# Mixture of experts in a decoder: scatter finished expert tiles to token order, or gather them at the end

### What does this kernel compute?

```
def _L1_ffn_ref(x, gate_w, w_gate, w_up, w_down, sw_gate, sw_up, sw_down, expert_bias):
    E, K, D, F = 16, 2, 256, 176
    def _swiglu(x, wg, wu, wd):
        return jax.nn.silu(x @ wg.T) * (x @ wu.T) @ wd.T
    logits = flat @ gate_w.T
    probs = jax.nn.softmax(logits, axis=-1)
    _, top_idx = jax.lax.top_k(logits + expert_bias, K)
    top_w = jnp.take_along_axis(probs, top_idx, axis=-1)
    top_w = top_w / jnp.sum(top_w, axis=-1, keepdims=True)
    combine = jnp.sum(jax.nn.one_hot(top_idx, E, dtype=flat.dtype) * top_w[..., None], axis=1)
    for e in range(E):
        out = out + combine[:, e:e + 1] * _swiglu(flat, w_gate[e], w_up[e], w_down[e])
    out = out + _swiglu(flat, sw_gate, sw_up, sw_down)
    return out.reshape(b, s, d)
...
x = _layernorm(x + _L0_attn_ref(...)); x = _layernorm(x + _L0_xattn_ref(...)); x = _layernorm(x + _L0_ffn_ref(...))
x = _layernorm(x + _L1_attn_ref(...)); x = _layernorm(x + _L1_xattn_ref(...))
x = _layernorm(x + _L1_ffn_ref(...))
```

### Which lines change?

`route_and_send` puts routing, row scatter and the whole shared expert into one block: the shared expert's lap 0 stands inside the routing, and GpSimd begins the scatter when the places are ready. The rows live in `XS`, twice for each token (once for each expert), each with two more columns: the slot of token and expert in the final order, and the weight. Both travel with the row to `sorted_rows`. The expert loop scales a finished tile by the weight column in the ScalarE copy that it had, and stores it by an indirect DMA to the slots in column D; padding rows have a slot in a part of `expert_out` that nobody reads. It has eight row buffers (four before), four output buffers (two) and is unrolled by eight (four). The last stage loads `expert_out` densely, from SyncE; GpSimd adds the two halves, and VectorE adds the shared expert's result. The zeroing of `sorted_rows` is followed by a DMA that writes the padding's slots, one word for each row. Weights and semaphores of earlier stages are laid out anew.

```diff
-            eng.tensor_copy(self.c.X[:, bass.ds(2 * D * b.n, 2 * D)],
-                            self.rows[b.par][:, :, :].rearrange("p t d -> p (t d)")).then_inc(self.pool_scale, chain.one())
+            for dst, src in self.keeps(b):
+                eng.tensor_copy(dst, src).then_inc(self.pool_scale, chain.one())
...
+
+    def keeps(self, b):
+
+        rows = self.rows[b.par][:, :, :]
+        if self.twice:
+            return [(self.c.XS[:, bass.ds(2 * b.n, 2), k, 0:D], rows) for k in range(KE)]
+        return [(self.c.X[:, bass.ds(2 * D * b.n, 2 * D)], rows.rearrange("p t d -> p (t d)"))]
...
             @block.gpsimd
             def _(eng):
+                eng.tensor_copy(c.XS[:, :, :, D].rearrange("p t k -> p (t k)").bitcast(U32), c.slot_of[:, :]).then_inc(c.pool_const, 1)
...
+                    residual=(residual[:, :, :], lambda eng, b: eng.wait_ge(pool_res, b.count(1, 1))), twice=True)
...
-def route_experts(c):
+ROW = D + 2
+DUMP = KE * B * S
+HELD = 8
+
+
+def route_and_send(c):
 
     nc = c.nc
     with ExitStack() as stack:
         c.stack = stack
         bank_l, bank_r, bank_n = c.psum("re_l", (P, TILES, E)), c.psum("re_r", (P, TILES, E)), c.psum("re_n", (P, E))
+        c.shared.place("se")
+        shared = c.shared
...
                     eng.max_index(best_i[:, t, :], best[:, t, :], biased[:, t, :]).then_inc(dve_route, chain.one())
                 eng.wait_ge(dve_route, chain.so_far())
                 eng.tensor_copy(best_f[:, :, :], best_i[:, :, 0:KE]).then_inc(dve_route, chain.one())
+                shared.hide(eng, Lap(0))
                 eng.wait_ge(dve_route, chain.so_far())
...
-                eng.tensor_tensor(c.row_weights[:, :].rearrange("p (t k) -> p t k", k=KE), w[:, :, :],
+                eng.tensor_tensor(c.XS[:, :, :, D + 1], w[:, :, :],
                                   w_inv[:, :].unsqueeze(2).broadcast_to([P, TILES, KE]), ALU.mult).then_inc(dve_route, chain.one())
...
                 eng.scalar_tensor_tensor(place[:, :], starts[:, :], float(P), ranks[:, :], ALU.mult, ALU.add).then_inc(dve_route, chain.one())
                 eng.wait_ge(dve_route, chain.so_far())
                 eng.tensor_copy(c.places[:, :], place[:, :]).then_inc(dve_route, chain.one())
+                PLACES_READY[0] = chain.k
+                shared.keep(eng, Lap(0))
+                shared.hide(eng, Lap(1))
 
                 eng.tensor_tensor(done[:, :, :], end[:, :].unsqueeze(1).broadcast_to([P, MTILES, E]),
                                   c.iota[:, 0:MTILES].unsqueeze(2).broadcast_to([P, MTILES, E]), ALU.is_le).then_inc(dve_route, chain.one())
@@ -2016,13 +2040,29 @@
                 eng.tensor_reduce(expert[:, :], done[:, :, :], AX.X, ALU.add).then_inc(dve_route, chain.one())
                 eng.wait_ge(dve_route, chain.so_far())
                 eng.tensor_scalar(c.tile_expert[:, :], expert[:, :], float(E - 1), None, ALU.min).then_inc(dve_route, chain.one())
+                for b in range(2, B):
+                    shared.keep(eng, Lap(b - 1))
+                    shared.hide(eng, Lap(b))
+                shared.keep(eng, Lap(B - 1))
                 eng.wait_ge(dve_route, chain.so_far())
+
+            @block.gpsimd
+            def _(eng):
+                eng.wait_ge(c.in_mixture, 32)
+                eng.wait_ge(c.pool_const, 3)
+                eng.wait_ge(dve_route, PLACES_READY[0])
+                for s in range(SLOTS_E):
+                    eng.indirect_dma_start(c.d_sorted, bass.IndirectOffsetOnAxis(ap=c.places[:, s:s + 1], axis=0),
+                                           c.XS[:, s // KE, s % KE, :], None).then_inc(sent, 16)
+                eng.wait_ge(sent, 16 * SLOTS_E)
 
             @block.tensor
             def _(eng):
                 for t in range(TILES):
                     last = eng.transpose(bank_l[:, t, :], c.logits_t[:, t * P:(t + 1) * P], c.ident[0:E, 0:E])
                 last.then_inc(pe, 1)
+                shared.up(eng, Lap(0))
+                shared.down(eng, Lap(0))
                 eng.wait_ge(dve_route, BOTH_READY[0])
 
                 eng.matmul(bank_r[:, :, :], c.below_b[:, :], both[:, TILES:, :], start=True, stop=False)
@@ -2032,11 +2072,19 @@
                 for t in range(TILES):
                     last = eng.matmul(bank_n[:, :], c.ones_b[:, :], both[:, TILES + t, :], start=t == 0, stop=t == TILES - 1)
                 last.then_inc(pe, 1)
+                shared.up(eng, Lap(1))
+                for b in range(2, B):
+                    shared.up(eng, Lap(b))
+                    shared.down(eng, Lap(b - 1))
+                shared.down(eng, Lap(B - 1))
...
             @block.scalar
             def _(eng):
+                shared.silu(eng, Lap(0))
                 eng.wait_ge(dve_route, EXP_READY[0])
                 eng.activation(exps[:, :, :], less[:, :, :], ACT.Exp).then_inc(act_exps, 1)
+                for b in range(1, B):
+                    shared.silu(eng, Lap(b))
...
@@ -2095,38 +2143,7 @@
         eng.wait_ge(self.pe_y, b.count(1, 1))
         at = bass.ds(2 * D * b.n, 2 * D)
         eng.tensor_tensor(self.c.with_shared[:, at].rearrange("p (t d) -> p t d", t=2), self.bank_y[b.par][:, :, :],
-                          self.c.X[:, at].rearrange("p (t d) -> p t d", t=2), ALU.add).then_inc(self.dve_y, 1)
-
-
-def scatter(c):
-
-
-    nc = c.nc
-    with ExitStack() as stack:
-        c.stack = stack
-        c.shared.place("sc")
-        sent = c.sem("sc_rows_sent")
-        with nc.Block() as block:
-            @block.gpsimd
-            def _(eng):
-                eng.wait_ge(c.in_mixture, 32)
-                for s in range(SLOTS_E):
-                    t = s // KE
-                    eng.indirect_dma_start(c.d_sorted, bass.IndirectOffsetOnAxis(ap=c.places[:, s:s + 1], axis=0),
-                                           c.X[:, t * D:(t + 1) * D], None).then_inc(sent, 16)
-                eng.wait_ge(sent, 16 * SLOTS_E)
...
+                          self.c.XS[:, 2 * b.n:2 * b.n + 2, 0, 0:D], ALU.add).then_inc(self.dve_y, 1)
...
         bank_h = [c.psum(f"ex_h{p}", (P, 2, P)) for p in range(2)]
         bank_y = [c.psum(f"ex_y{p}", (P, D)) for p in range(2)]
-        rows = [c.sb(f"ex_rows{q}", [P, D]) for q in range(AHEAD)]
+        rows = [c.sb(f"ex_rows{q}", [P, ROW]) for q in range(HELD)]
         x_t = [c.sb(f"ex_x_t{p}", [P, DC, P]) for p in range(2)]
         act = [c.sb(f"ex_act{p}", [P, F]) for p in range(2)]
         hidden = [c.sb(f"ex_hidden{p}", [P, FP]) for p in range(2)]
         hidden_t = [c.sb(f"ex_hidden_t{p}", [P, 2, P]) for p in range(2)]
-        y = [c.sb(f"ex_y_sb{p}", [P, D]) for p in range(2)]
-        loaded = [c.sem(f"ex_loaded{q}") for q in range(AHEAD)]
-        kept = c.sems("ex_kept")
+        y = [c.sb(f"ex_y_sb{q}", [P, D]) for q in range(AHEAD)]
+        loaded = [c.sem(f"ex_loaded{q}") for q in range(HELD)]
+        kept = [c.sem(f"ex_kept{q}") for q in range(HELD)]
         pe_x, act_x, pe_u, act_u, dve_h = (c.sem("ex_" + n) for n in ("pe_x", "act_x", "pe_u", "act_u", "dve_h"))
         pe_h, dve_ht, pe_y, act_y = (c.sem("ex_" + n) for n in ("pe_h", "dve_ht", "pe_y", "act_y"))
         dve_init = c.sem("ex_dve_init")
@@ -2155,21 +2172,24 @@
             def _(eng):
                 def load(n):
 
-                    if n.past(AHEAD):
-                        eng.wait_ge(pe_x, n.back(AHEAD).count(1, 1))
-                    eng.dma_start(rows[n.low % AHEAD][:, :], c.d_sorted[bass.ds(P * n.n, P), :]
-                                  ).then_inc(loaded[n.low % AHEAD], 16)
-                laps(eng, [(load, (0,))], AHEAD, MTILES, AHEAD)
+                    if n.past(HELD):
+                        eng.wait_ge(kept[n.low % HELD], n.back(HELD).landed(1, HELD))
+                    eng.dma_start(rows[n.low % HELD][:, :], c.d_sorted[bass.ds(P * n.n, P), :]
+                                  ).then_inc(loaded[n.low % HELD], 16)
+                laps(eng, [(load, (0,))], HELD, MTILES, HELD)
 
             @block.gpsimd
             def _(eng):
 
                 def store(n):
                     eng.wait_ge(act_y, n.count(1, 1))
-                    eng.dma_start(c.d_expert_out[bass.ds(P * n.n, P), :], y[n.par][:, :]).then_inc(kept[n.par], 16)
-                laps(eng, [(store, (0,))], 2, MTILES)
-                for p in range(2):
-                    eng.wait_ge(kept[p], 16 * (MTILES // 2))
+                    apart(c, eng)
+                    eng.indirect_dma_start(c.d_expert_out, bass.IndirectOffsetOnAxis(
+                        ap=rows[n.low % HELD][:, D:D + 1].bitcast(U32), axis=0), y[n.low % AHEAD][:, :], None
+                        ).then_inc(kept[n.low % HELD], 16)
+                laps(eng, [(store, (0,))], HELD, MTILES, HELD)
+                for q in range(HELD):
+                    eng.wait_ge(kept[q], 16 * (MTILES // HELD))
 
             @block.tensor
             def _(eng):
@@ -2177,11 +2197,11 @@
                 eng.wait_ge(c.in_w7, 16)
 
```

(141 more changed lines are left out.)

40 lines of the change are left out of this document (17 added, 23 removed).

### Where does the old version spend its time?

The page is one execution under the profiler, slowest core; times in us unless marked ns, Lnnn a source line. Parts: engine busy times, 40 slices in busy tenths (PEclk is TensorE's granted clock), DMA queues, the critical chain, the costliest instruction groups (busy, mean ns, idle before and its releaser), DMA issues. The chain is left out here.

```text
span 1253.0 us, 16682 instructions
## 1 busy us (share of the span) xinstructions
PE 967.4 (77%) x4832; PEld 702.3 (56%) x4833; DVE 624.7 (50%) x1493; ACT 359.3 (29%) x745; POOL 265.6 (21%) x352
## 2 busy tenths in 40 slices
PE   7357788868998799999998996667775567989840
PEld 6224454446776677787777674344543455656530
DVE  5546767732333475555552354576774522222245
ACT  4214344432332322222221121333431102333300
POOL 7000001001111022211211023112321361111166
PEclk9669999988999899999999998789897688999975
DMA  7665522100000000000000900000000322222124
GB/s 260 186 190 145 158 76 63 40 1 13 11 9 2 1 1 1 1 1 1 0 1 10 377 25 0 0 1 1 1 1 16 157 97 80 87 81 87 63 80 126
DMA packets 43288, 76.73 MB, mean 61 GB/s; under 512 B 6880, under 2 KB 34400, under 8 KB 41824
## 3 DMA queue, kind: packets, MB, share of 16 engines
q1 hardware_dynamic: 37856, 61.34, 15.6%
q0 software_dynamic: 5376, 14.69, 3.5%
HBM read 50.71 MB, written 25.17 MB: 61 GB/s over the span
## 5 line engine op out<-in xcount | busy, mean ns | idle before, releaser
L1071 PE MATMUL ff_u<-XT,pack 128*128 128x256 f32 (+1 forms) x640 | 147.1, 383 | 17.4 <-DVE ff_hidden L1257 16.6
L1071 PEld LDWEIGHTS ff_u<-XT,pack 128*128 128x128 f32 x640 | 118.6, 190 | 42.2 <-DVE ff_hidden L1257 26.1
L214 POOL TENSOR_SCALAR n_spread<-n_moments 128x2 f32<-128x2 f32 x40 | 8.8, 219 | 506.8 <-DVE n_moments L188 506.8
L597 DVE TENSOR_REDUCE at_neg_max<-at_row 128x2 f32<-128x512 f32 x128 | 80.2, 682 | 52.6 <-PE at_row L465 51.4
L564 ACT ACTIVATE at_probs<-at_col 128x1024 f32<-128x1024 f32 x64 | 65.5, 1024 | 64.6 <-PE at_col L479 64.5
L1094 PE MATMUL ff_y<-pack,ff_hidden 128*128 128x256 f32 x368 | 81.1, 380 | 1.9 <-DVE ff_hidden L1264 1.9
L1130 ACT ACTIVATE ff_act<-ff_u 128x256 f32<-128x256 f32 (+1 forms) x80 | 33.9, 427 | 169.2 <-PE ff_u L1071 169.1
L465 PE MATMUL at_row<-ks,qs 96*128 96x256 bf16 x256 | 50.1, 301 | 40.8 <-PEq L311 18.8
L1094 PEld LDWEIGHTS ff_y<-pack,ff_hidden 128*128 128x128 f32 x368 | 69.2, 190 | 11.7 <-DVE ff_hidden L1264 2.7
L2203 PE MATMUL ex_u<-pack,ex_x_t 128*128 x192 | 70.3, 489 | 0.0
L1257 DVE TENSOR_TENSOR ff_hidden<-ff_act,ff_u 128x256 f32<-128x256 f32 x64 | 26.7, 418 | 75.9 <-ACT ff_act L1130 75.7
(11 more groups left out here) (290 smaller groups left out, 1970.1 us busy)
## 6 DMA issues: line engine op xcount, KB each, us to landing
pack<-in_pack SPq DMA_DIRECT2D x1, 6424.0 KB, 19.0
sorted_rows<-zeros SPq DMA_DIRECT2D x1, 6144.0 KB, 36.2
ex_rows<-sorted_rows SPq DMA_DIRECT2D x48, 128.0 KB, 2.1
expert_out<-ex_y_sb POOLq DMA_DIRECT2D x48, 128.0 KB, 2.1
pack<-in_pack SPq DMA_DIRECT2D x4, 1088.0 KB, 13.6
m_down<-in_pack SPq DMA_DIRECT2D x1, 4096.0 KB, 12.8
pack<-in_pack SPq DMA_DIRECT2D x3, 1024.0 KB, 10.5
parts_q<-ph_parts_q SPq DMA_DIRECT2D x8, 384.0 KB, 2.9
```

The source lines that it names most:

```text
L597: eng.tensor_reduce(neg_max[:, t, G * g + 2 * pair:G * g + 2 * pair + 2], bank_row[:, 2 * pair:2 * pair + 2, :], AX.X, ALU.max, negate=Tru ...
L1071: last = eng.matmul(bank_u[u % 2][:, w, :], weights[:, i, col:col + P], c.XT[:, bass.ds(i * B * S + S * b.n, S)], start=i == 0, stop=i == ...
```

### How fast was the old version?

| | us |
|---|---|
| median of the runs | 1254.39 |
| span of the profiled execution | 1253.0 |
| busy: TensorE, VectorE, ScalarE, GpSimd | 967.4, 624.7, 359.3, 265.6 |
| routing, first logits transposed to places ready | 969.4 to 986.5 |
| row scatter, first issue to last | 989.93 to 1029.42 |
| first issue of a row load of the expert loop | 1034.92 |
| stores of the expert loop, first to last issue | 1045.43 to 1190.45 |
| last stage, first gather issued to last normalisation done | 1197.65 to 1250.4 |

### What happened to the run time?

The edit saved 1.8% of the run time.

The changed kernel takes 1230.98 us, the median of 4 runs (1230.15 to 1234.77), against 1254.58 for the kernel before: a ratio of 0.9818, with a 95% interval of 0.9804 to 0.9832. The profiled execution has a span of 1228.2 us (1253.0 before). So the time fell by 1.8%, clear of the noise; 1.7% was forecast.

The account below looks back on a forecast made before the run. From the routing on: row scatter by GpSimd's issues, expert loop bound by TensorE, last stage bound by GpSimd's gathers. Sum: 1254.4 - 23 (last stage) + 2 (later scatter and stores) = 1233 us, range 1226 to 1241.

Parts of the forecast that it names:

- The last stage: Last stage, bound by GpSimd's 32 gathers: dense loads make it 29 to 30 us instead of 52.7, a gain of 23.
- a loss of 2: Routing and expert loop: the scatter starts about 1 us later and the last stores land perhaps 1 us later.
- The rival: Last stage, posed with a follow-up: gain came from shared expert's quarter and weighting leaving; no chance given.
- The indirect stores in the loop: Expert loop: indirect issues of 0.97 us replace direct ones of 0.54, fit in 3.09 a tile; length kept.
- The strongest way to slower: Expert loop: slow indirect stores exhaust eight row buffers, 3.7 us a tile, 29 us more, 1262 us; slower overall 0.03.
- The routing: Routing chain: lap 0 delays the places by 4 us, the removed block boundary returns 3.4; scatter about 1 us later.
- Laps 2 to 7 of the shared expert: Beside the row scatter: the seven laps after lap 0 take 5.2 us each and end before the scatter does.
- The rounded attention: Stage before the routing: the prediction, which starts from the routing, had no term or size for it.
- a later end of the last stores: End of the expert loop: the last stores land perhaps 1 us later.

### Why was the prediction right, and which terms of it were not?

The prediction was 1233 us (1226 to 1241), by a gain of 23 us in the last stage and a loss of 2; the kernel took 1230.98 against 1254.58 before. The main cause, the last stage, was forecast as it came; that the total lies within 2 us of the forecast is partly luck, because three smaller terms were wrong by 7.3, 5.1 and 3.7 us and mostly cancelled.

**The last stage: right, and the main cause.** The step was that the last stage was paced by GpSimd issuing 32 gathers at 1.25 to 1.3 us, and that the expert loop, bound by TensorE, has room for the same kind of issue. (The prediction put the 6.2 us of a batch down to four gathers alone; they take 5.2 of it, and GpSimd's scaling the other 1.0.) From the first fetch to the end of the span the last stage went from 55.4 to 31.5 us, which is 23.8 of the 24.8 us by which the profiled span shrank. With the gathers alone put back into the changed kernel (and the loop's stores direct) it took 54.9 us and the kernel 1256.84 us, as slow as the kernel before. The rival, that the gain came from the shared expert's quarter leaving that stage, fell: moved alone in the kernel before it left the time at 1254.24 us. In the changed kernel VectorE's batches start (1221.99 - 1201.71) / 7 = 2.90 us apart (2.8 was forecast, from the durations of VectorE's and GpSimd's work), and the stage lasts 28.9 us from its first load to its last normalisation (29 to 30 was forecast).

**The indirect stores in the loop: right that they are free, wrong that the loop keeps its length.** The expected price was none, because 0.97 us of issue fits in 3.1 us a tile. GpSimd still idles 110.3 us there, and the loop with direct stores was no shorter (152.0 against 150.4 us). The strongest way to slower, tiles of 3.7 us because the eight row buffers run out, did not happen. But the loop got 5.1 us shorter, which the prediction had at nothing: it did not price the turn of the loop, where TensorE runs out of unrolled tiles and goes back to the loop's start. The timeline of TensorE in the changed kernel, around one turn (start and length in us):

```profile
1105.36 0.41 PE L2204 MATMUL ex_x<-const,ex_rows 128*128 128x128 f32 x2
...
1108.23 0.41 PE L2204 MATMUL ex_x<-const,ex_rows 128*128 128x128 f32 x2
...
1111.98 0.41 PE L2204 MATMUL ex_x<-const,ex_rows 128*128 128x128 f32 x2 [0.97 <-issue]
...
1115.11 0.41 PE L2204 MATMUL ex_x<-const,ex_rows 128*128 128x128 f32 x2 [0.38 <-issue]
...
1117.99 0.41 PE L2204 MATMUL ex_x<-const,ex_rows 128*128 128x128 f32 x2
```

A tile takes 2.87 to 2.89 us, but 3.75 and 3.13 at a turn, which is 1.1 us more. The kernel before turns every four tiles, 11 times instead of 5, with 3.5 and about 3.0 us where its other tiles take 2.9 to 3.1, so about 0.7 us a turn. Unrolling the kernel before by eight took 3.0 us off its loop (152.5 us).

The other 2.1 us seem to have two parts. The changed kernel with the gathers put back has the same unrolling, row buffers and output buffers, and its loop takes 152.0 us; so these buffers and the earlier shared expert add some 0.5 us, which is within the 0.8 us by which unchanged loops differ. The last 1.6 us came only with the indirect stores (150.4 us, and 150.0 with the second copy moved). Away from the turns a tile takes 2.87 to 2.92 us with them and 2.95 to 3.04 with direct stores. In all, TensorE stands idle before its first matmul of a tile, with nothing in the profile that it waited for, for 13.7 us of the loop in the kernel before, 10.6 with the unrolling alone, 11.2 with direct stores in the changed kernel and 6.6 in the changed kernel. Why an indirect store should leave TensorE less idle is not shown.

**The routing: mis-sized.** Lap 0 of the shared expert inside the routing was to delay the places by some 4 us, and the boundary that went was to return 3.4. The places come 16.6 us after the routing's first matmul, 16.9 before: no delay in that execution. TensorE had stood idle in that stretch, and its granted clock was 0.50 to 0.59 when the rank matmuls ran; with lap 0 in it the clock was 1.00 by then, and the 15 rank matmuls behind it take 1.80 us instead of 3.38. The gain hangs on when the clock rises: with the second copy moved, the clock stayed at half through most of lap 0, and the places came after 18.2 us. The scatter then starts 1.2 us after the places and not 3.6. Laps 2 to 7 of the shared expert follow each other at 6.56 us and not 5.2 (lap 2 comes 8.24 us after lap 1), since VectorE starts the next lap's product only after the sum of the last; they end behind the last scatter issue, not before it as forecast, which would account for the 0.4 us by which that stage grew. No run isolates this.

**The rounded attention: not in the sum at all, and the largest miss.** The sum had no term for this stage. The diff adds a second GpSimd copy of each batch's normalised rows there, 0.6 us in a stage where GpSimd is idle most of the time. The stage grew by 7.3 us. Adding only that copy to the kernel before made it grow from 184.2 to 191.5 us (total 1266.09 us); leaving it in the changed kernel but moving it into GpSimd's idle stretch brought the stage to 184.7 and the kernel to 1222.9 us. The mechanism is seen in the timeline of the kernel before at the same batch:

```profile
880.96 1.30 POOL L1891 TENSOR_TENSOR ra_residual<-X,pack 128x512 f32<-128x512 f32 x1
881.36 0.68 DVE L1343 TENSOR_REDUCE ra_x_peak<-X 128x2 f32<-128x512 f32 x1
...
881.95 0.34 DVE L1346 TENSOR_SCALAR ra_o_step<-ra_o_peak 128x2 f32<-128x2 f32 x1
882.20 0.16 DVE L1346 TENSOR_SCALAR ra_x_step<-ra_x_peak 128x2 f32<-128x2 f32 x1
```

The tiny tensor_scalar of VectorE ends at 882.29, right after GpSimd's residual add ends at 882.26, although the same form takes 0.16 us behind it. In the changed kernel the copy has pushed the add 0.55 us later against VectorE's chain, the add ends at 883.21, and the instruction lasts 0.86 us, to 883.24. Its median over eight batches is 402 ns before, 946 after, 970 with the copy alone, and 386 with the copy moved. TensorE waits for that chain: from one batch's tensor_scalar to the next it is 20.86, 20.94 and 20.77 us in the changed kernel where it was 20.32, 20.41 and 20.25, so a batch is about 0.5 us longer. The Trainium skill (SBUF — State Buffer, "Who interferes with whom") says that VectorE and GpSimd share one port pair, held exclusively for a whole instruction, and that a tensor_scalar in a two-port mode that comes second blocks until the other ends. In this trace the times agree, down to an instruction with two elements in each partition; the mode in which it ran is not in the trace.

Half a microsecond in each batch does not make 7.3. Most of the rest is in one batch, which took 23.30 us instead of 20.00. In it TensorE stood idle for 3.33 us before 906.72, and its granted clock was at half. Busy time and clock by stretch (us; busy and number of PE, PEld, DVE, ACT, POOL; granted clock; DMA share; GB/s), first the changed kernel, then the kernel before:

```profile
895.00:905.00 10.00, 5.72 (x34) 3.93 (x32) 9.45 (x19) 4.42 (x9) 6.01 (x8) 1.00 0.00 0
905.00:912.00 7.00, 5.28 (x19) 4.72 (x20) 2.19 (x8) 1.62 (x2) 0.00 (x0) 0.55 0.00 0
...
895.00:905.00 10.00, 6.41 (x29) 4.99 (x28) 9.93 (x22) 4.33 (x8) 5.06 (x6) 0.83 0.00 0
905.00:912.00 7.00, 6.06 (x40) 3.90 (x40) 2.27 (x5) 1.63 (x2) 0.00 (x0) 1.00 0.00 0
```

0.55 is nearly all at the lower level, 1.2 GHz of 2.4; the eight matmuls at 907.63 take 1.91 us there, and 1.04 in the kernel before, whose clock was 1.00 in that stretch. The kernel before is not free of such spells: it has one somewhat earlier (0.83 over 895 to 905), and others throughout the stage. In the changed kernel the spell comes later and lasts longer. Added up from the granted clock of 1 us stretches, TensorE was at half clock for some 54 us of the stage in the changed kernel and 47 in the kernel before. In the changed kernel with the gathers put back, whose code is the same in this stage, it was 48 us; the VectorE instruction was as long there, that batch took 20.55 us, and the stage took 187.8 us, 3.6 over the kernel before. So about half of the 7.3 us is the blocking itself, and the rest depends on what a half-clock spell meets; the split was read from traces, of one execution each, and not isolated.

The errors partly cancelled: +7.3 in the attention that was not forecast, against -5.1 in the loop and -2.7 in the routing, where +1 was forecast for the scatter's start. The 1 us forecast for a later end of the last stores did not come either: from the last store to the last stage's first fetch it is 6.9 us, 7.2 before.

### What carries over to other kernels?

Price a chain of indirect DMAs by its issues on GpSimd (1.25 us each here), and put them in a stage that another engine bounds: 32 of them cost 24 us at the end of the kernel, and 48 cost nothing in the loop. Work added to an idle GpSimd is not free when it moves another of its instructions onto a VectorE instruction of the critical chain; look at what it will stand beside, and test by moving it. Read the diff to its edges, since the largest unforecast term was a copy two stages ahead of the change's subject. Compare the granted clock of a whole stage, not only of the stretch that looks slow: a half-clock spell that seems new may have stood elsewhere before.

### What did the hardware show that was not expected?

A VectorE tensor_scalar with 128x2 elements, 0.16 us when alone, took up to 1.30 us beside a GpSimd tensor_tensor and ended within 0.03 us of it. A copy of 0.6 us a batch, eight times 0.6 = 4.9 us of work off the path, cost 11.7 us of the total when added to the kernel before (1266.09 against 1254.43), of which 7.3 are in its own stage and the rest is unexplained. And TensorE's unexplained idle time in the expert loop was shorter beside indirect stores (6.6 us) than beside direct ones (11.2 us).
